# One-core ViT tower: expert rows scattered at another tick from a copied tile, four patch embeddings behind the score loop, two packs together

**Trace summary.** The page is one execution under the profiler, slowest core; times in us unless marked ns, Lnnn a source line. Parts: engine busy times, 40 slices in busy tenths (PEclk is TensorE's granted clock), DMA queues, the critical chain, the costliest instruction groups (busy, mean ns, idle before and its releaser), DMA issues.

```text
span 2932.0 us, 55603 instructions
## 1 busy us (share of the span) xinstructions
PE 2150.3 (73%) x20869; PEld 1417.9 (48%) x20869; DVE 2097.7 (72%) x4261; ACT 1680.4 (57%) x1526; POOL 703.2 (24%) x547
## 2 busy tenths in 40 slices
PE   3577776777777776777677777767777868677678
PEld 2434453545454454545354545444454535256467
DVE  2588878786878687886878787878788686733233
ACT  0275767565747566666656575756566666633233
POOL 1113221222313041313122221313041211113044
PEclk6687879796878788887879787888788785868589
DMA  7613030302122130303030212112030000047455
GB/s 93 71 13 49 7 46 7 49 10 38 21 30 30 13 46 13 46 13 45 3 50 10 38 21 37 22 21 38 13 46 1 9 1 5 6 126 170 112 144 150
DMA packets 166505, 121.86 MB, mean 42 GB/s; under 512 B 40343, under 2 KB 157015, under 8 KB 166224
## 3 DMA queue, kind: packets, MB, share of 16 engines
q1 hardware_dynamic: 127632, 91.57, 20.4%
q0 software_dynamic: 14336, 14.46, 1.9%
q10 hardware_dynamic: 24256, 12.00, 1.6%
HBM read 95.64 MB, written 23.02 MB: 40 GB/s over the span
## 4 chain that ended last, share of the span: by engine, by line
PE 38%; DVE 24%; issue 13%; ACT 12%; POOL 7%; DMA 2%; SPq 1%; ACTq 1%; DVEq 0%; POOLq 0%
DVE kbuf L846 6%; PE psum L1415 6%; ACT trig_buf L1208 6%; PE psum L1480 6%; PE psum L1589 5%; PE psum L1605 4%; POOL rstd L559 3%; DVE m L913 3%; ACT trig_buf L1275 3%; DVE bn L774 2%; DVE kbuf L854 2%; PE psum L1400 2%; DVE x_room L787 2%; PE psum L1435 1%; PE psum L1653 1%
## 5 line engine op out<-in xcount | busy, mean ns | idle before, releaser
L1208 ACT ACTIVATE trig_buf<-kbuf 128x2320 f32<-128x2320 int16 x512 | 1067.7, 2134 | 124.6 <-PE psum L1480 91.9
L1480 PE MATMUL psum<-trig_buf,trig_w 128*32 128x290 f32 x8192 | 693.4, 466 | 133.2 <-ACT trig_buf L1208 127.3
L846 DVE TENSOR_SCALAR kbuf<-x2T,lut_s,lut_b 128x580 int16<-128x580 f32 x1024 | 620.6, 667 | 6.9 <-ACT x2T L1171 6.9
L1480 PEld LDWEIGHTS psum<-trig_buf,trig_w 128*32 128x32 f32 x8192 | 238.2, 120 | 447.0 <-ACT trig_buf L1208 230.7
L856 DVE TENSOR_SCALAR kbuf<-kbuf 128x4640 int16<-128x4640 int16 x256 | 354.5, 1385 | 8.8
L1415 PE MATMUL psum<-packed_room,patch_w_room 96*128 96x143 f32 x1024 | 211.6, 384 | 89.3 <-POOL packed_room L583 81.8
L1415 PEld LDWEIGHTS psum<-packed_room,patch_w_room 96*128 96x128 f32 x1024 | 199.2, 276 | 103.8 <-POOL packed_room L583 83.3
L1275 ACT ACTIVATE trig_buf<-psum 73x1160 f32<-73x1160 f32 (+1 forms) x128 | 145.0, 1133 | 182.0 <-PE psum L1589 181.8
L556 POOL TENSOR_SCALAR ve<-mv 116x5 f32<-116x5 f32 x80 | 29.6, 370 | 857.6 <-DVE mv L779 857.4
L1589 PE MATMUL psum<-qk_room 32*73 32x145 f32 (+1 forms) x2048 | 146.9, 426 | 113.2 <-ACT trig_buf L1275 110.0
L913 DVE TENSOR_REDUCE m<-psum 73x8 f32<-73x1160 f32 (+1 forms) x128 | 173.7, 1357 | 71.1 <-PE psum L1571 71.1
(11 more groups left out here) (337 smaller groups left out, 3464.9 us busy)
## 6 DMA issues: line engine op xcount, KB each, us to landing
patch_room<-in_x_dram SPq DMA_DIRECT2D x192, 143.0 KB, 4.3
patch_room<-in_x_dram SPq DMA_DIRECT2D x192, 142.3 KB, 6.0
expert_rows<-pad_rows SPq DMA_DIRECT2D x58, 129.0 KB, 7.4
patch_room<-in_L_ffn_W_dram SPq DMA_DIRECT2D x14, 256.0 KB, 3.5
trig_w<-in_L_ffn_W_dram SPq DMA_DIRECT2D x13, 256.0 KB, 3.3
patch_room<-expert_rows SPq DMA_DIRECT2D x12, 258.0 KB, 4.6
trig_w<-expert_rows SPq DMA_DIRECT2D x11, 258.0 KB, 4.3
patch_room<-in_L_ffn_W_dram ACTq DMA_DIRECT2D x10, 256.0 KB
```

What stands on the lines that cost most here:

```text
L846: i = v.tensor_scalar(kbuf[:, b, 1, j], x2T[:, :], lut_s[:, n:n + 1], lut_b[:, n:n + 1], ALU.mult, ALU.add)
L1208: a.activation(trig_buf[:, g % 2, cs], kbuf[:, g % KB, cs], ACT.Sin, bias=MINUS_PI, scale=FROM_LUT).then_inc(t_act, 1)
L1480: i = mm(acc_ps[32 * j:32 * j + 32, half, 0:HALF], trig_w[:, at:at + 32], trig_buf[:, g % 2, cs, j, HALF * half:HALF * half + HALF], start ...
```

**Timings so far.**

- median of 3 runs: 2935.93 us (2934.34 to 2945.39)
- profiled execution: 2933.7 us, span 2932.0 us
- mean granted TensorE clock: 0.807 of full speed
- busy: PE, weight loads: 2150.3 us (73%), 1417.9 us (48%)
- busy: DVE, ACT, POOL: 2097.7 us (72%), 1680.4 us (57%), 703.2 us (24%)
- chain that ended last: PE 38%, DVE 24%, issue 13%, ACT 12%, POOL 7%, DMA 2%

**Reference program.**

```
h = concat(cls_tok, patch_embed(x, W, b, cls) + pos)      # 16x16 patches, 143 + 2 tokens
h = h + inner_step_attention(layernorm(h), ...)           # "front"
h = h + sin_cos_ffn(layernorm(h), ...)                    # "trig": 64 sines and cosines a feature
h = h + causal_attention_post_norm(layernorm(h), ...)     # "back", first half: h3
x4 = layernorm(h)
t  = layernorm(x4 + mha(x4)) * g + b                      # "back", second half
e, gw = argmax, max of softmax(t @ gate_W + gate_b)       # "route"
h = h + gw * (gelu(t @ W1[e] + b1[e]) @ W2[e] + b2[e])    # "tail"
```

**Change tried.**

- The residual h3 gets a tile of its own (`h3_tok`); GpSimd copies it into the rows at tick 20. VectorE's h3 now waits for the copy of the chunk before and no longer for the scatter.
- GpSimd scatters the rows at tick 14, after the back's work of that tick and ahead of the front's, where it was tick 9; the last chunk's are still at tick 9.
- On TensorE the first embedding leaves the score loop, and the fourth leaves tick 1 of the next body. In their order the four stand behind the o4 transposes, behind the onT transposes, and (two) behind the wo product.
- GpSimd packs image 3 right behind image 2 at the end of the body, no longer at tick 0 of the next, and takes the last layer norm of the back after the packs.
- Two setup rows now share space with `wnew`.

```diff
--- before.py
+++ after.py
@@ -76,6 +76,7 @@
 STEPS_IN_ROUTE = {1: (18,), 3: (19,), 5: (20,), 7: (21,), 10: tuple(range(22, EARLY + 2))}
 PADS_AT = 16
 RUN_TICK = 9
+SCATTER_TICK = 14
 PLACED = 4 + E - 1 + 11 + 3
 NOWHERE = 16384
 ATTN = 5 * T + 2 * IMGS * D
@@ -113,7 +114,7 @@
 BACK_DVE = ("mask3a", "mask3b", "max3", "sub3", "sum3", "rec3", "p3", "y3",
             "bny", "lny", "zy", "h3", "bn4", "ln4", "x4",
             *(f"s4_{r}" for r in range(2 * IMGS)), "qm0", "qm1", "rsum", "on")
-BACK_POOL = ("epsy", "rstdy", "eps4", "rstd4", "x4b")
+BACK_POOL = ("epsy", "rstdy", "eps4", "rstd4", "x4b", "h3copy")
 ROUTE_PE = ("tT", "gate", "rank")
 ROUTE_ACT = ("tTa", "tTb", "gexp")
 ROUTE_DVE = ("y4", "bn5", "ln5", "z5", "t5", "glog", "gmax", "gsub",
@@ -246,7 +247,7 @@
         x4b_tok = x4_tok
         rows = sb("rows", [TT, NT, ROW])
         t_tok = rows[:, :, 0:D]
-        h3_tok = rows[:, :, D:2 * D]
+        h3_tok = sb("h3_tok", [TT, NT, D])
         v4 = sb("v4", [QA, 2, IMGS, H, 32])
         m4 = sb("m4", [QA, 2, 128])
         r4 = sb("r4", [TT, NT * H])
@@ -275,8 +276,7 @@
         wt = trigf[:, 1536:1536 + C * PS * PS].rearrange("d (b c a) -> d b c a", b=PS, c=C)
         su_col = sb("su_col", [128, 8])
         we_col = sb("we_col", [128, HD])
-        bq_row = sb("bq_row", [1, 2, NJ, 32])
-        bk_row = sb("bk_row", [1, 2, NJ, 32])
+        bq_row, bk_row = (wnew[0:1, 2 * k:2 * k + 2].rearrange("p g (j i) -> p g j i", j=NJ) for k in range(2))
         odd_w = attn_flat[0:C * PS, 1024:1024 + PS // 2 * D]
 
 
@@ -404,6 +404,11 @@
 
         dve_waited, pool_waited, sp_waited, act_waited = (sem(f"{n}_waited") for n in ("dve", "pool", "sync", "act"))
 
+        def need_routed(eng, c):
+
+            if not isinstance(c, int) or c > 0:
+                eng.wait_ge(routed, 80 * c)
+
         def take_waits(engine, waited):
 
             engine.sem_inc(waited, 1)
@@ -612,10 +617,16 @@
                     nc.gpsimd.tensor_tensor(x4b_tok[:, :, :], x4_tok[:, :, :],
                                             bo_row[0:TT].unsqueeze(1).to_broadcast([TT, NT, D]),
                                             ALU.add).then_inc(b_pool, 1)
-
-            def route(tick, c):
-                if tick == 9:
+                if tick == 20:
+                    need_routed(pool, c)
+                    take_waits(pool, pool_waited)
+                    nc.gpsimd.tensor_copy(rows[:, :, D:2 * D], h3_tok[:, :, :]).then_inc(b_pool, 1)
+
+            def route(tick, c, at):
+                if tick == at:
                     need(pool, r_dve, ROUTE_DVE, "run", c)
+                    take_waits(pool, pool_waited)
+                    need(pool, b_pool, BACK_POOL, "h3copy", c)
                     take_waits(pool, pool_waited)
                     if isinstance(c, int) and c == CHUNKS - 1:
                         pool.wait_ge(padded, 16 * E * PADS)
@@ -641,22 +652,20 @@
                 if k >= 2:
                     store_tile(k - 2)
 
-            for m in range(3):
+            for m in range(IMGS):
                 pack(m, 0)
             pool.wait_ge(loaded_w, LOADED)
             pool.wait_ge(su_dve, SU_DVE)
 
             def body(i, embeds=True, fronts=True, trigs=True, backs=True, routes=True, steps={}, end_steps={}):
                 for tick in range(TICKS):
-                    if tick == 0 and fronts:
-                        pack(3, i + 1)
                     for m in range(2):
                         if embeds and tick == 4 + 3 * m:
                             pack(m, i + 2)
-                    if routes:
-                        route(tick, i - 2)
                     if backs:
                         back(tick, i - 1)
+                    if routes:
+                        route(tick, i - 2, SCATTER_TICK if backs else RUN_TICK)
                     if fronts:
                         front(tick, i + 1)
                     for k in steps.get(tick, ()):
@@ -668,10 +677,11 @@
                     hold(i + 1)
                 if embeds:
                     pack(2, i + 2)
+                    pack(3, i + 2)
+                if backs:
+                    ln(r_dve, ROUTE_DVE, "5", EPS, i - 1, r_pool, ROUTE_POOL)
                 for k in end_steps.values():
                     step(k)
-                if backs:
-                    ln(r_dve, ROUTE_DVE, "5", EPS, i - 1, r_pool, ROUTE_POOL)
 
             body(-1, trigs=False, backs=False, routes=False)
             body(0, backs=False, routes=False)
@@ -895,7 +905,7 @@
                     need(dve, b_dve, BACK_DVE, "zy", c)
                     need(dve, b_pool, BACK_POOL, "rstdy", c)
                     need(dve, n_pool, NORM_POOL, "hb3", c)
-                    need_routed(dve, c)
+                    need(dve, b_pool, BACK_POOL, "h3copy", c - 1)
                     for t in range(NT):
                         i = v.scalar_tensor_tensor(out=h3_tok[:, t], in0=z_tok[:, t], scalar=rstd["y"][:, t:t + 1],
                                                    in1=hb3_tok[:, t], op0=ALU.mult, op1=ALU.add)
@@ -1005,11 +1015,6 @@
                     if isinstance(c, int) and c == CHUNKS - 2:
                         need(dve, r_dve, ROUTE_DVE, "run", c)
                         v.tensor_copy(pad_start[:, :], run[0:1]).then_inc(padded_at, 1)
-
-            def need_routed(eng, c):
-
-                if not isinstance(c, int) or c > 0:
-                    eng.wait_ge(routed, 80 * c)
 
             dve.wait_ge(su_dve, SU_DVE)
 
@@ -1684,8 +1689,6 @@
                     else:
                         fill(0)
                     scores(1, i, c)
-                    if i == 0:
-                        fill(1)
                 weighted(IMGS - 1, c, trig_c)
                 need(pe, b_act, BACK_ACT, f"pv_{IMGS - 1}", c)
                 for t in range(NT):
@@ -1693,12 +1696,12 @@
                         i = tr(bk_flat[0:TT, 128 * (2 * t + g):128 * (2 * t + g) + 128], o4T[:, g, TT * t:TT * t + TT],
                                ident[:, :])
                 i.then_inc(b_pe, 1)
-                fill(2)
+                fill(1)
                 if end_steps:
                     step(end_steps["o4"])
                 need(pe, b_dve, BACK_DVE, "on", c)
                 transposed(on_tok, bk_flat).then_inc(b_pe, 1)
-                fill(3)
+                fill(2)
                 if end_steps:
                     step(end_steps["onT"])
                 need(pe, b_act, BACK_ACT, "onTb", c)
@@ -1706,17 +1709,17 @@
                     i = mm(bk_flat[0:TT, 1024 + D * t:1024 + D * t + D], onT[:, TT * t:TT * t + TT], wo4[:, :],
                            start=True, stop=True)
                 i.then_inc(b_pe, 1)
+                fill(3)
+                fill(4)
 
             pe.wait_ge(copied_w, 16)
-            for m in range(IMGS - 1):
+            for m in range(IMGS):
                 embed(m, 0)
             weights()
             pe.wait_ge(su_dve, SU_DVE)
 
             def body(i, embeds=True, fronts=True, trigs=True, backs=True, routes=True, steps={}, end_steps={}):
                 for tick in range(TICKS):
-                    if fronts and tick == 1:
-                        embed(IMGS - 1, i + 1)
                     if backs:
                         back(tick, i - 1)
                     if routes:
@@ -1736,7 +1739,7 @@
                 if backs:
                     back_end(i - 1, i if trigs else i - 1, fill, end_steps)
                 else:
-                    for k in range(IMGS):
+                    for k in range(IMGS + 1):
                         fill(k)
 
             body(-1, trigs=False, backs=False, routes=False)
```

**Predicted.** No engine alone bounds a chunk; the chain passes between in-order lists. 8.2 us won less 7.8 lost gives 0.4 us a chunk, times 13, plus 2 us in the last body: 7 us, so 2928 us, range 2888 to 2962.

**After the run.** The kernel now needs 1.3% more time.

The changed kernel takes 2974.41 us (median of 4 runs, 2968.79 to 2982.76) against 2936.64 us before: the ratio is 1.0129, 95% interval 1.0106 to 1.0152, or 38 us slower. Its profiled execution has a span of 2975.8 us at a granted clock of 0.811.

A forecast was written before the change was run, and what follows sets the result against it.

The forecast's parts named there:

- The gain at the head of a chunk: Score loop to next transposes: first embedding leaves, 2.8 us; fourth's pack wait shrinks, 3.5 us estimated; 6.3 us together.
- The gain at h3: At h3, DVE idles 2.23 us for the scatter's landing; the deviation on POOL leaves about 1.9 us to win.
- The loss at the scatter: Tick 14: second norm's deviation stands behind the scatter, 8.9 us later; 1.1 us comes back, 7.8 us lost a chunk.
- The strongest way to slower: DVE's work at the head swallows some 3 us, TensorE's clock drops; each chunk loses 2.5 us, 2968 us in all.
- The way to a large gain: At tick 14 the scatter runs in 9 us; four us a chunk gained, 2880 us in all.

**Why the prediction was wrong.**

**The outcome.** 2928 us was forecast, 7 us faster; it was 2974.41 us, 38 us slower and outside the range of 2888 to 2962. Two costs of about the same size make it. The one that the forecast did not have is a stall at the jump of the hardware loop, where TensorE and VectorE fetch code while 1.7 MB of image loads are on the DMA queues: 63.5 us went away when only those loads were held back until after the jump (2910.95 us), and 60.2 us when the two engines' loops were written out (2914.17 us), which brought nothing to the kernel before (2939.69 us). The other is the scatter ahead of the second layer norm on GpSimd, which the forecast had: with the scatter put behind that norm and nothing else altered, the kernel took 2899.36 us, 75 us less.

**The gain at the head of a chunk (6.3 us forecast).** This is the step that failed. The head is the stretch from the score loop to the next chunk's transposes. The sum counted the work that leaves the score loop and the wait for the fourth pack, and took it that two embeddings more would fit ahead of the transposes with no other cost; the fetch at the jump was put at nothing. The work and the wait do go: the exponentials of the score loop come 2.8 us sooner, as forecast, and TensorE runs the last two embeddings with no wait. But moving the fourth pack also moved the loads that it sets free. Before, packs 2 and 3 were 32 us apart, and the second batch of loads began at about 1345 us, when TensorE had made its jump; after, both batches start just ahead of the jump. The first product of the body then waits 6.1 us on TensorE (59.2 us in 10 places over the run), and the first trig step 7.7 us on VectorE (79.2 us in 11 places, of which the one with no loads left is 0.7 us). The eviction of the next chunk's transposes starts 47.4 us into the chunk, against 47.8 before: next to nothing is won. In the one pass that comes without a jump it starts at 38.9 us against 48.2.

Of the Trainium skill, "Runtime: NRT & Kernel Launch", section "Instruction fetch mechanics", says that prefetch of code is sequential and that a taken branch whose target is not in the window held forces a DMA fetch before execution goes on. This case's trace agrees in kind: code packets of 0.02 MB move at the jump, and TensorE's first product comes 1.8 to 1.9 us after such a packet has landed with the loads held back, and 2.0 to 2.4 us after it with them on the queues. The idle without a releaser is 1.8 us in the mean in the one case and 5.9 us in the other.

**The gain at h3 (1.9 us forecast).** Head and h3 together were to bring x4 8.2 us sooner. In the pass without a jump the bias add on x4 ends at 96.4 us, against 105.1 us: 8.7 us. The sum came out there by luck, as two misses nearly cancel: the head alone brings 9.3 us, where 6.3 were forecast, and h3 none. In looped chunks the bias add ends at 105.2 us against 104.7. The 2.23 us for which VectorE stood before h3 in the chunk that was read come from a long scatter; over the whole run before the change VectorE waited at h3 for the scatter's landing in 4 places, 14.7 us in all, and with only the scatter's part of the change in, x4 came no sooner in the median chunk (105.1 us against 104.7). So the gain belongs to the four chunks with a long scatter: with the whole change in and the scatter put behind the second norm, these four take 11.2 us less than with the embeddings and packs alone.

**The loss at the scatter (7.8 us a chunk forecast).** The path is as forecast: the deviation of the second norm stands behind the scatter, VectorE waits for it (71.8 us over the run against 28.7), TensorE waits for VectorE, and the v product comes later. Two sizes were not. The scatter that was read, 13.3 us long, is one of four among sixteen that take 13 to 14 us; most take 10.6 us before and 8.6 us after. With 8.6 us the forecast's own sum gives 3.1 us, and the second norm does come 3.1 us later against x4 in the looped chunks. The other is a term that the sum put at nothing: behind the longer idle TensorE runs at a granted clock of 0.50, and the transposes, the trig group and the v products behind the norm take 5.97 us in a typical chunk and not 3.67, or 2.3 us more. The whole loss is 5.3 us in the looped chunks (0.5 us late at x4, 5.8 us late at the end) and 4.7 us in the pass without a jump (8.7 won, 4.0 left). With only the scatter's part of the change in, the kernel took 2992.02 us, 55 us slower, or 4.2 us for each of 13 chunks.

**The strongest way to slower (2968 us).** It was named as 2.5 us a chunk, by VectorE's own work at the head and by TensorE's clock after a longer idle. That the time came close is luck: looped chunks lose 5.8 us and not 2.5, chunks outside the loops gain, and the first cause was not the one. VectorE and TensorE stood at the jump; in the pass without one the head kept its whole gain, 9.3 us, so VectorE's own work did not swallow it. The clock plays its part, with the 2.3 us a chunk above behind the norm. What it costs at the jump, where the first trig group takes 2.16 us as well, was not measured by itself.

**The way to a large gain (2880 us).** Its condition was a scatter that runs in 9 us at its new place, and it came true, with 8.6 us; the gain of four us a chunk did not. It stands only in the pass without a jump, where the chunk is 4.0 us shorter.

**How the parts add up.** A looped chunk was to win 6.3 us at the head and 1.9 us at h3 and to lose 7.8 us, 0.4 us won; it won 0.4 us at the head, lost 0.9 us up to x4 and 5.3 us behind it, 5.8 us lost. By parts of the change: embeddings and packs alone were 22 us faster, all of it from the three chunks that have no jump with image loads beside it. The scatter alone was 55 us slower. Together that is 33 us slower; measured 38 us. With the image loads held back, looped chunks take 157.3 us against 158.0 before: 0.7 us won, near the 0.4 us that the forecast gave for a chunk, though its terms are other than forecast.

**What stays open.** Both cures in one kernel (loads past the jump, and scatter behind the norm) were not run; if they add, 2974 - 63 - 75 gives an estimate of 2836 us. Why some scatters take 3 to 4 us longer stays open. That the code packets wait behind image packets rests on the idle's coming and going with those loads and on the packets' times: over ten jumps of TensorE they start 1.1 to 2.4 us after its last product ends with the loads on the queues, and 0.9 to 1.3 us before that end with the loads held back. At which point of the queues they wait, no run shows.

**What to carry to other kernels.**

When a change moves the release of a buffer, follow it to the transfers that this release starts, and look at what else needs the DMA queues then; at the edge of a hardware loop that was the code itself. Here this fetch showed as an idle with the releaser "issue" at the first instruction of a loop's body, as many times as the loop jumps back, and a body outside the loop or the first pass into it showed what the schedule is worth without it. On an in-order engine, put long work that nobody waits for behind the short work that others wait for: here one exchange of two calls in the same tick was worth 75 us. Price a wait by more than its own length: 3.1 us of delay at the norm cost TensorE 2.3 us more, as it came back at half its clock. And read a duration in several chunks before it goes into a sum: the scatter that was read was one of four long ones among sixteen.

**What the runs showed of the hardware.**

- A jump back in TensorE's loop cost 1.8 us of idle in the mean (17.6 us in 10 places) with only code packets on the DMA queues and 5.9 us (59.2 us in 10 places) with 1.7 MB of loads on them; on VectorE 0.8 us (8.9 us in 11) and 7.8 us (78.5 us in 10). Straight code beside the same loads showed no such idle.
- With the loads beside it, the code packet of TensorE's jump took 1.7 to 1.8 us and not 0.9 to 1.4, and started 1.1 to 2.4 us after the end of the last product and not 0.9 to 1.3 us before it.
- Behind an idle of 4.06 us TensorE's granted clock was 0.50 (1.2 GHz), and five transposes, 16 trig products and 16 v products took 5.97 us; with no such idle and the clock at 1.00 they took 3.67 us.
- The scatter of five tiles held GpSimd for 10.6 us in tick 9 and for 8.6 us in tick 14 (typical chunks); its first instruction took 3.35 us in the one place and 1.51 us in the other.
- VectorE's normalisation of five tiles took 3.30 us beside a pack on GpSimd (1342.33 us, before) and 1.37 us with GpSimd nearly idle (1356.37 us, after).
